# Token tile loop of a local and latent attention kernel: the transposed sum and the output projection moved later in TensorE's round, the latent scores placed between the two maxima on DVE

## The chip, the cores and the metric

The kernel runs on 8 cores of one Trainium2 chip; each core computes its own 2048 tokens, and no core waits for another. The time is that of the slowest core in microseconds (us) of device time. PE is TensorE (PEld its weight loads), DVE is VectorE, ACT is ScalarE, POOL is GpSimd, SP is SyncE, which here only issues transfers.

## The reference, cut to what matters

```
xn = layernorm(x)                                  # x: 4 x 4096 x 1024
q, k, v = split(xn @ qkv_w + qkv_b)                # 16 heads of 64
local   = softmax(q k^T / 8, causal window of 128) v
rq      = xn @ rq_w;  rk, rv from 64 pooled latents # 4 latent heads of 64
lattn   = softmax(rq rk^T / 8, earlier chunks only)
remote  = (lattn @ rv) @ rout_w
gate    = sigmoid(local @ gl_w + remote @ gr_w)    # per token and head
mixed   = gate * local + (1 - gate) * remote
attn    = mixed @ out_w + out_b
y = x + attn + ffn(xn)                             # ffn: ternary weights, 8-bit activations
```

## The kernel before, in words

Three stages follow each other, with all engines joined between them: layer norm and transposes (to about 248 us of the profiled execution), attention (to about 707 us), feed-forward (the rest). The change touches the attention stage only.

Attention is one loop over 16 token tiles of 128 tokens, with one extra pass: round `t` runs from 0 to 16. Each engine has its own program for a round, written out by hand, and executes it strictly in that order; semaphores (`wait_ge`, `then_inc`) join the engines. A round works on three tiles at once: the projections of tile `t+1` (`nxt`: keys and queries in halves, `qk_chunk`, L617; values in halves, `v_chunk`, L625; latent queries, `rq_chunk`), the scores and values of tile `t` (`now`), and the gating and output projection of tile `t-1` (`prev`).

PE writes into eight PSUM banks. `pb[0]` to `pb[3]` hold scores, `pb[4]` what is transposed, `pb[5]` the weighted values. `pb[6]` and `pb[7]` are shared by all else: the latent scores, every projection half, the transposed sum, the output projection, the remote term (L853). Each time the next writer of such a bank waits until the one before it has been copied out, by DVE or by ACT.

The steps of tile `t` that the prediction speaks of:

- `scores(t, 0)` and `scores(t, 1)` (L648 to L661), each for eight heads in two groups; DVE takes the maximum of each of four groups (`row_max`, L933), ACT the exponentials (`exps`, L1158), PE transposes them (`p_turn`, L672), DVE copies the result (`pt_copy`, L941), PE multiplies by the values (`values`, L682), ACT copies that out (`values_copy`, L1169).
- Latent scores: PE writes them to `pb[6]` (L751, L755). DVE takes their maximum (L1012) and subtracts it (L1015, semaphore `lsub`), ACT takes the exponential (L1184), DVE sums and scales them into `lpb` (L1075 to L1088, `lnorm`), PE transposes `lpb` (L813), DVE copies to `lpT` (L1100, `lt_evac`). PE may write the second half of the keys to `pb[6]` only after `lsub`.
- Gate of the tile before: small DVE operations (L1024 to L1058) with one exponential on ACT (L1189), then `m1` on DVE (L1064) and `m2` on POOL (L1236), both shown as tile `m`.
- Transposed sum: PE turns `m1` and `m2` in 128-column pieces and adds them in PSUM by accumulation (L796, L798; `mt_mm` per half). ACT copies each half into `mixT` (L1200, `mt_evac`). PE multiplies by `Wout` (L822, 8 matmuls per half, `o_mm`), DVE adds the residual into `obuf` (L1111, `o_evac`), POOL stores it (L1242).
- Remote term: PE multiplies `lpT` by `RVO` (L853, `r_mm`), ACT copies it to `rem` (L1215, `r_evac`), POOL adds a bias (L1247).
- `q_copy` (L895, `q_evac`) and `k_copy` (L885, `k_evac`) are the DVE copies of projection halves. The copy of the second query half stands on DVE after the maxima of groups 2 and 3.
- ACT also sums the absolute values of six pieces of feed-forward weights each round (`slab_sum`, L1148), which SP loads ahead.

Of the kernel before, what the change touches and what calls it, by code (L numbers as in the profile page):

```python
# [40 lines left out]
def build_nc():  # L41
# [107 lines left out]
    m1 = NEXT("m1", [128, D], BF16)  # L149
# [462 lines left out]
    def pe_attn(e):  # L612
# [123 lines left out]
        for t in range(NT + 1):  # L736
# [40 lines left out]
            if prev:  # L777

                e.wait_ge(m1_done, t)
                e.wait_ge(m2_done, t)  # L780
                for half in range(2):
                    if half == 0 and nxt:
                        e.wait_ge(k_evac, 2 * t + 6)
                    elif half == 0 and now:
                        e.wait_ge(lsub, t + 1)
                    elif half == 0:
                        e.wait_ge(r_evac, 2 * t)
                    elif nxt:
                        e.wait_ge(q_evac, 2 * t + 3)
                    else:  # L790
                        e.wait_ge(rq_evac, t + 2)
                    for c in range(4):
                        f = slice(512 * half + 128 * c,
                                  512 * half + 128 * c + 128)
                        dst = pb[6 + half][:, 128 * c:128 * c + 128]
                        e.matmul(dst, m1[:, f], identb[:, :],  # L796
                                 start=True, stop=False)
                        inst = e.matmul(dst, m2[:, f], identb[:, :],  # L798
                                        start=False, stop=True)
                    inst.then_inc(mt_mm, 1)  # L800
            if nxt:
                if prev:
                    e.wait_ge(mt_evac, 2 * t - 1)
                else:
                    e.wait_ge(k_evac, 2 * t + 6)
                qk_chunk(pb[6], 0, 1, t + 2).then_inc(q_mm, 1)
# [9 lines left out]
            if prev:  # L816
                e.wait_ge(mt_evac, 2 * t)
                for half in range(2):
                    if half == 1 and nxt:
                        e.wait_ge(q_evac, 2 * t + 4)  # L820
                    for kk in range(8):
                        inst = e.matmul(pb[7 - half][:, :], mixT[:, kk, :],  # L822
                                        Wout[:, kk,
                                             512 * half:512 * half + 512],
                                        start=(kk == 0), stop=(kk == 7))
                    inst.then_inc(o_mm, 1)
# [4 lines left out]
            if nxt:  # L831
                if prev:
                    e.wait_ge(o_evac, 2 * t - 1)
                else:
                    e.wait_ge(q_evac, 2 * t + 3)
                v_chunk(pb[7], 0, t + 2).then_inc(v_mm, 1)
            if now:
                e.wait_ge(ex_done, 4 * t + 4)
                e.wait_ge(pt_evac, 4 * t + 3)
                p_turn(t, 3)  # L840
                e.wait_ge(a_evac, 4 * t + 2)
                values(t, 2)
                for half in range(2):
                    if half == 0 and prev:
                        e.wait_ge(o_evac, 2 * t)
                    elif half == 0:
                        e.wait_ge(q_evac, 2 * t + 4)
                    elif nxt:
                        e.wait_ge(v_evac, 2 * t + 5)
                    else:  # L850
                        e.wait_ge(o_evac, 2 * t - 1)
# [5 lines left out]
                    inst.then_inc(r_mm, 1)  # L857
            if nxt:
# [23 lines left out]
    def dve_attn(e):  # L882
# [120 lines left out]
        for t in range(NT + 1):  # L1003
# [3 lines left out]
            if now:  # L1007
                row_max(t, 0)
                row_max(t, 1)
# [8 lines left out]
                                op=Alu.subtract).then_inc(lsub, 1)  # L1018
            if nxt:
# [76 lines left out]
            if now:  # L1096
                e.wait_ge(lt_mm, t + 1)
                if prev:
# [3 lines left out]
                              ).then_inc(lt_evac, 1)  # L1102
            if prev:
# [4 lines left out]
                for half in range(2):  # L1108
# [3 lines left out]
                                    in0=pb[7 - half][:, :],  # L1112
# [581 lines left out]
```

## Time and profile before

| | us |
|---|---|
| median of the runs | 1555.59 (1555.51 to 1557.63) |
| the profiled execution, its own time | 1558.93 |
| its span on core 0, the slowest | 1557.0 |
| spans of the eight cores | 1538.7 to 1557.0 |
| PE busy on core 0 | 1177.6 (76% of the span) |
| DVE busy | 727.5 (47%) |
| ACT busy | 606.7 (39%) |
| POOL busy | 207.9 (13%) |

All rows and times of the profile are those of core 0 in one execution, counted from the start of its span. A row of a timeline gives the start, the time from the first start to the last end of a run of equal instructions, and in brackets how long the engine had been idle and whose work ended the idle time. Instructions of PE and DVE overlap a little with their successors, so the distance from start to start is less than the length shown.

### The profile page before, as it was taken

How to read it: one execution, taken by the hardware profiler on the slowest of the kernel's cores; microseconds unless marked ns; L12 is line 12 of the kernel's file. 1: busy time of each engine (PE TensorE's matmuls, PEld its weight loads, DVE VectorE, ACT ScalarE, POOL GpSimd, SP SyncE). 2: the span in 40 equal slices, each digit the busy share in tenths (PEclk: the TensorE clock that was granted, in tenths of full speed). 3: DMA queues.
4: the chain of work that ended last, by engine and by line, in shares of the span. 5: the costliest groups of instructions: out<-in, count | busy, mean ns of one | idle time of the engine just before them, and what ended most of it. 6: DMA issues, size and time to landing. Idle time of an engine off the chain costs nothing.

```text
span 1557.0 us, 24575 instructions; the slowest of 8 cores (1538.7 to 1557.0 us)
## 1 busy us (share of the span) xinstructions
PE 1177.6 (76%) x9088; PEld 654.9 (42%) x9088; DVE 727.5 (47%) x1247; ACT 606.7 (39%) x929; POOL 207.9 (13%) x143
## 2 busy tenths in 40 slices
PE   2222247888888888852666429999999999999987
PEld 1111026566666666630222114444444444444443
DVE  4443456666676767652445533344333333334411
ACT  2433223556565565653666671222222221222200
POOL 3451150322223222220000000000000000000000
PEclk9655559999999999986888759999999999999988
DMA  7759821545546445437677660111111100110010
GB/s 177 193 133 184 191 68 42 163 125 151 171 126 182 146 140 174 125 121 243 230 236 245 215 208 1 34 35 35 35 34 35 35 20 16 34 35 28 28 51 31
DMA packets 44819, 174.10 MB, mean 112 GB/s; under 512 B 5664, under 2 KB 7968, under 8 KB 38560
## 3 DMA queue, kind: packets, MB, share of 16 engines
q1 hardware_dynamic: 34272, 141.08, 30.5%
q0 software_dynamic: 10432, 31.46, 8.2%
q8 instruction: 75, 1.23, 0.3%
q14 instruction: 40, 0.33, 0.1%
HBM read 162.03 MB, written 20.97 MB: 118 GB/s over the span
## 4 chain that ended last, share of the span: by engine, by line
PE 60%; DVE 12%; issue 9%; DMA 8%; ACT 7%; POOL 3%; SPq 0%; DVEq 0%; POOLq 0%; ACTq 0%
PE psum L1478 13%; PE psum L1480 13%; PE psum L1491 7%; PE psum L1493 7%; PE psum L617 5%; ACT slab L1322 4%; PE psum L625 4%; PE psum L822 4%; DVE m L1064 3%; DMA xq_scr<-xqt 3%; POOL xb L501 2%; DMA slab<-wu_l 2%; PE psum L1465 2%; DMA xb<-x_other 1%; DVE smax L933 1%
## 5 line engine op out<-in xcount | busy, mean ns | idle before, releaser
L1478 PE MATMUL psum<-WG,XQ 128*128 128x512 fp8e4 x1024 | 400.2, 391 | 73.3 <-DVE H L1394 45.4
L1480 PE MATMUL psum<-WU,XQ 128*128 128x512 fp8e4 x1024 | 399.4, 390 | 0.0
L1331 ACT ACTIVATE sg_sb<-psum,gsc 128x512 f32<-128x512 f32 x128 | 86.7, 684 | 481.8 <-PE psum L1478 481.8
L1491 PE MATMUL psum<-WD,xh 128*128 128x512 fp8e4 x512 | 197.8, 386 | 6.4 <-DVE yb L1424 6.4
L1493 PE MATMUL psum<-WD,xh 128*128 128x512 fp8e4 x512 | 197.8, 386 | 0.0
L1478 PEld LDWEIGHTS psum<-WG,XQ 128*128 128x128 bf16 x1024 | 102.7, 100 | 201.6 <-issue 90.8
L1394 DVE SCALAR_TENSOR_TENSOR H<-psum,usc,sg_sb 128x512 f32<-128x512 f32 x128 | 95.9, 749 | 194.2 <-ACT sg_sb L1331 194.2
L617 PE MATMUL psum<-XN,Wqkv 128*128 128x128 bf16 x2112 | 135.9, 225 | 51.8 <-DVE lsf L1015 25.1
L1480 PEld LDWEIGHTS psum<-WU,XQ 128*128 128x128 bf16 x1024 | 102.4, 100 | 123.8 <-issue 12.6
L617 PEld LDWEIGHTS psum<-XN,Wqkv 128*128 128x128 bf16 x2112 | 127.1, 101 | 57.4 <-issue 57.0
L1383 DVE TENSOR_SCALAR xh<-psum 128x1024 bf16<-128x1024 f16 x64 | 41.3, 686 | 220.9 <-PE psum L1465 220.9
L1322 ACT ACTIVATE slab<-slab,wsc 128x2048 int16<-128x2048 f32 x48 | 118.8, 2553 | 28.1 <-DMA slab<-wg_l 24.0
L1158 ACT ACTIVATE P<-psum,smax 128x256 bf16<-128x256 f32 x256 | 100.8, 484 | 57.3 <-DVE smax L933 57.3
L1523 POOL DMA_DIRECT2D y<-yb x16 | 8.5, 532 | 837.9 <-DVE yb L1424 837.9
L1148 ACT ACTIVATE slabA<-slabA 128x1024 f32<-128x1024 f32 x96 | 102.1, 1088 | 0.0
L1399 DVE TENSOR_REDUCE hmax<-H 128x1 f32<-128x512 f32 x128 | 87.8, 686 | 13.9 <-DVE H L1394 0.9
L933 DVE TENSOR_REDUCE smax<-psum 128x4 f32<-128x1024 f32 x64 | 75.3, 1219 | 12.7 <-PE psum L661 12.7
L1491 PEld LDWEIGHTS psum<-WD,xh 128*128 128x128 bf16 x512 | 50.8, 99 | 69.4 <-issue 11.0
L1493 PEld LDWEIGHTS psum<-WD,xh 128*128 128x128 bf16 x512 | 50.8, 99 | 62.5 <-issue 4.2
L456 PE MATMUL psum<-identb,xnb 128*128 128x128 bf16 x136 | 14.8, 276 | 81.0 <-ACT xnb L426 54.1
L625 PE MATMUL psum<-Wqkv,XN 128*128 128x512 bf16 x272 | 63.9, 379 | 7.0 <-ACT rem L1215 7.0
L1339 ACT ACTIVATE H<-H,sh_t 128x1024 f32<-128x1024 f32 x64 | 68.0, 1136 | 2.9 <-DVE sh_t L1415 2.9
(164 smaller groups left out, 1460.2 us busy)
## 6 DMA issues: line engine op xcount, KB each, us to landing
slabA<-wg_l SPq DMA_DIRECT2D x32, 512.0 KB, 6.0
slabA<-wu_l SPq DMA_DIRECT2D x32, 512.0 KB, 6.9
slabA<-wd_l SPq DMA_DIRECT2D x32, 512.0 KB, 6.4
slab<-wg_l SPq DMA_DIRECT2D x16, 1024.0 KB, 7.3
slab<-wu_l SPq DMA_DIRECT2D x16, 1024.0 KB, 8.5
slab<-wd_l SPq DMA_DIRECT2D x16, 1024.0 KB, 7.7
xb<-x_own SPq DMA_DIRECT2D x16, 512.0 KB, 11.2
xb<-x_other SPq DMA_DIRECT2D x16, 512.0 KB, 11.3
```

Source lines behind the costliest of these rows:

```text
L617: inst = e.matmul(bank[:, 128 * oc:128 * oc + 128], Wqkv[:, kk, c0:c0 + 128], XN[:, j, kk, :], start=(kk == 0), stop=(kk == 7))
L625: inst = e.matmul(bank[:, :], XN[:, j, kk, :], Wqkv[:, kk, c0:c0 + 512], start=(kk == 0), stop=(kk == 7))
L933: e.tensor_reduce(out=smax[:, g % 2, :], in_=s_view(g % 2), axis=AX.XY, op=Alu.max, negate=True).then_inc(mx_done, 1)
L1148: e.activation(out=slabA[:, idx % 4, :], in_=slabA[:, idx % 4, :], func=AFT.Abs, accum_out=absS[:, idx:idx + 1]).then_inc(abs_done, 1)
L1158: inst = e.activation(out=P[:, g % 2, i, :].rearrange("p (b j) -> p b j", b=2), in_=s_view(g % 2)[:, i, :, :], func=AFT.Exp, bias=smax[:, ...
L1322: e.activation(out=slab_ints(idx), in_=slab[:, idx % 4, :], func=AFT.Copy, scale=wsc[:, mat:mat + 1]).then_inc(slab_round, 1)
L1394: e.scalar_tensor_tensor(out=hp, in0=pb[2 + i % 2][:, :], scalar=usc[:, t:t + 1], in1=sg_sb[:, i % 2, :], op0=Alu.mult, op1=Alu.mult).then ...
L1399: e.reduce_max(hmax[:, 8 * t + nt:8 * t + nt + 1], hp, axis=AX.X, apply_absolute_value=True).then_inc(hmax_ready, 1)
L1478: gi = e.matmul(bg[:, :], XQ[:, t % 4, kk, :], WG[:, kk, sl], start=(kk == 0), stop=(kk == 7))
L1480: ui = e.matmul(bu[:, :], XQ[:, t % 4, kk, :], WU[:, kk, sl], start=(kk == 0), stop=(kk == 7))
L1491: e.matmul(pd[:, 0:512], xh[:, k % 2, kc, :], WD[:, kc, 0:512], start=(kc == 0), stop=(kc == 31))
L1493: inst = e.matmul(pd[:, 512:1024], xh[:, k % 2, kc, :], WD[:, kc, 512:1024], start=(kc == 0), stop=(kc == 31))
```

## The change

On PE the transposed sum of tile `t-1` leaves its place ahead of the second query half. It now stands after the transposes of `lpb`, its first half in `pb[7]` after the first query half has been copied out, its second half in `pb[6]` after the second has. The output projection moves from before `p_turn(t, 2)` to after the first value half, its halves in `pb[6]` and `pb[7]`. The remote term follows it directly, and `p_turn(t, 3)` and `values(t, 2)` come after that. On DVE the latent maximum and subtraction stand between `row_max(t, 0)` and `row_max(t, 1)`, and the two additions into `obuf` behind `pt_copy(t, 2)` and the first `v_copy`. On ACT the two `mixT` copies stand behind `exps(t, 2)` and `values_copy(t, 1)`, and `values_copy(t, 2)` behind the two `rem` copies. Nothing is added or removed; only order, banks and the waits that belong to them differ.

```diff
--- before.py
+++ after.py
@@ -774,35 +774,8 @@
                 e.wait_ge(a_evac, 4 * t)
                 values(t, 0)
                 scores(t, 1)
-            if prev:
-
-                e.wait_ge(m1_done, t)
-                e.wait_ge(m2_done, t)
-                for half in range(2):
-                    if half == 0 and nxt:
-                        e.wait_ge(k_evac, 2 * t + 6)
-                    elif half == 0 and now:
-                        e.wait_ge(lsub, t + 1)
-                    elif half == 0:
-                        e.wait_ge(r_evac, 2 * t)
-                    elif nxt:
-                        e.wait_ge(q_evac, 2 * t + 3)
-                    else:
-                        e.wait_ge(rq_evac, t + 2)
-                    for c in range(4):
-                        f = slice(512 * half + 128 * c,
-                                  512 * half + 128 * c + 128)
-                        dst = pb[6 + half][:, 128 * c:128 * c + 128]
-                        e.matmul(dst, m1[:, f], identb[:, :],
-                                 start=True, stop=False)
-                        inst = e.matmul(dst, m2[:, f], identb[:, :],
-                                        start=False, stop=True)
-                    inst.then_inc(mt_mm, 1)
             if nxt:
-                if prev:
-                    e.wait_ge(mt_evac, 2 * t - 1)
-                else:
-                    e.wait_ge(k_evac, 2 * t + 6)
+                e.wait_ge(k_evac, 2 * t + 6)
                 qk_chunk(pb[6], 0, 1, t + 2).then_inc(q_mm, 1)
             if now:
                 e.wait_ge(pt_evac, 4 * t + 2)
@@ -814,47 +787,69 @@
                 e.transpose(bank[:, 128:256], lpb[:, 128:256],
                             identb[:, :]).then_inc(lt_mm, 1)
             if prev:
-                e.wait_ge(mt_evac, 2 * t)
+
+                e.wait_ge(m1_done, t)
+                e.wait_ge(m2_done, t)
                 for half in range(2):
-                    if half == 1 and nxt:
+                    if half == 0 and nxt:
+                        e.wait_ge(q_evac, 2 * t + 3)
+                    elif half == 0:
+                        e.wait_ge(rq_evac, t + 2)
+                    elif nxt:
                         e.wait_ge(q_evac, 2 * t + 4)
-                    for kk in range(8):
-                        inst = e.matmul(pb[7 - half][:, :], mixT[:, kk, :],
-                                        Wout[:, kk,
-                                             512 * half:512 * half + 512],
-                                        start=(kk == 0), stop=(kk == 7))
-                    inst.then_inc(o_mm, 1)
+                    elif now:
+                        e.wait_ge(lsub, t + 1)
+                    else:
+                        e.wait_ge(r_evac, 2 * t)
+                    for c in range(4):
+                        f = slice(512 * half + 128 * c,
+                                  512 * half + 128 * c + 128)
+                        dst = pb[7 - half][:, 128 * c:128 * c + 128]
+                        e.matmul(dst, m1[:, f], identb[:, :],
+                                 start=True, stop=False)
+                        inst = e.matmul(dst, m2[:, f], identb[:, :],
+                                        start=False, stop=True)
+                    inst.then_inc(mt_mm, 1)
             if now:
                 e.wait_ge(ex_done, 4 * t + 3)
                 e.wait_ge(lt_evac, t + 1)
                 p_turn(t, 2)
             if nxt:
                 if prev:
-                    e.wait_ge(o_evac, 2 * t - 1)
+                    e.wait_ge(mt_evac, 2 * t - 1)
                 else:
                     e.wait_ge(q_evac, 2 * t + 3)
                 v_chunk(pb[7], 0, t + 2).then_inc(v_mm, 1)
-            if now:
-                e.wait_ge(ex_done, 4 * t + 4)
-                e.wait_ge(pt_evac, 4 * t + 3)
-                p_turn(t, 3)
-                e.wait_ge(a_evac, 4 * t + 2)
-                values(t, 2)
+            if prev:
+                e.wait_ge(mt_evac, 2 * t)
                 for half in range(2):
-                    if half == 0 and prev:
-                        e.wait_ge(o_evac, 2 * t)
+                    if half == 1 and nxt:
+                        e.wait_ge(v_evac, 2 * t + 5)
+                    for kk in range(8):
+                        inst = e.matmul(pb[6 + half][:, :], mixT[:, kk, :],
+                                        Wout[:, kk,
+                                             512 * half:512 * half + 512],
+                                        start=(kk == 0), stop=(kk == 7))
+                    inst.then_inc(o_mm, 1)
+            if now:
+                for half in range(2):
+                    if prev:
+                        e.wait_ge(o_evac, 2 * t - 1 + half)
                     elif half == 0:
                         e.wait_ge(q_evac, 2 * t + 4)
-                    elif nxt:
+                    else:
                         e.wait_ge(v_evac, 2 * t + 5)
-                    else:
-                        e.wait_ge(o_evac, 2 * t - 1)
                     for pair in range(2):
                         inst = e.matmul(pb[6 + half][:, :], lpT[:, pair, :],
                                         RVO[:, pair,
                                             512 * half:512 * half + 512],
                                         start=(pair == 0), stop=(pair == 1))
                     inst.then_inc(r_mm, 1)
+                e.wait_ge(ex_done, 4 * t + 4)
+                e.wait_ge(pt_evac, 4 * t + 3)
+                p_turn(t, 3)
+                e.wait_ge(a_evac, 4 * t + 2)
+                values(t, 2)
             if nxt:
                 e.wait_ge(r_evac, 2 * t + 1)
                 v_chunk(pb[6], 1, t + 2).then_inc(v_mm, 1)
@@ -1006,7 +1001,6 @@
             prev = t >= 1
             if now:
                 row_max(t, 0)
-                row_max(t, 1)
                 e.wait_ge(ls_mm, t + 1)
                 lsc = pb[6][:, 0:256].rearrange("p (h l) -> p h l", h=4)
                 e.tensor_reduce(out=lm[:, :], in_=lsc, axis=AX.X,
@@ -1016,6 +1010,7 @@
                                 in1=lm[:, :].unsqueeze(2).broadcast_to(
                                     [128, 4, 64]),
                                 op=Alu.subtract).then_inc(lsub, 1)
+                row_max(t, 1)
             if nxt:
                 k_copy(pb[7], 0, t + 2)
             if prev:
@@ -1100,6 +1095,10 @@
                 e.tensor_copy(lpT[:, :, :].rearrange("p a n -> p (a n)"),
                               pb[4].bitcast(BF16)[:, 0:256]
                               ).then_inc(lt_evac, 1)
+            if now:
+                pt_copy(t, 2)
+            if nxt:
+                v_copy(pb[7], 0, t + 2)
             if prev:
                 k = t - 1
                 e.wait_ge(xadd, t)
@@ -1109,13 +1108,9 @@
                     e.wait_ge(o_mm, 2 * k + half + 1)
                     sl = slice(512 * half, 512 * half + 512)
                     e.tensor_tensor(out=obuf[:, k % 2, sl],
-                                    in0=pb[7 - half][:, :],
+                                    in0=pb[6 + half][:, :],
                                     in1=xres[:, k % 2, sl],
                                     op=Alu.add).then_inc(o_evac, 1)
-            if now:
-                pt_copy(t, 2)
-            if nxt:
-                v_copy(pb[7], 0, t + 2)
             if now:
                 pt_copy(t, 3)
             if nxt:
@@ -1192,6 +1187,9 @@
                 slab_sum(6 * t)
                 values_copy(t, 0)
                 slab_sum(6 * t + 1)
+            if now:
+                exps(t, 2)
+                values_copy(t, 1)
             if prev:
                 for half in range(2):
                     e.wait_ge(mt_mm, 2 * t - 1 + half)
@@ -1199,21 +1197,19 @@
                         e.wait_ge(o_mm, 2 * (t - 1))
                     e.copy(mixT[:, 4 * half:4 * half + 4, :].rearrange(
                         "p a n -> p (a n)"),
-                        pb[6 + half][:, :]).then_inc(mt_evac, 1)
-            if now:
-                exps(t, 2)
-                values_copy(t, 1)
+                        pb[7 - half][:, :]).then_inc(mt_evac, 1)
+            if now:
                 exps(t, 3)
                 slab_sum(6 * t + 2)
                 slab_sum(6 * t + 3)
                 slab_sum(6 * t + 4)
-                values_copy(t, 2)
                 if prev:
                     e.wait_ge(m2_done, t)
                 for half in range(2):
                     e.wait_ge(r_mm, 2 * t + half + 1)
                     e.copy(rem[:, 512 * half:512 * half + 512],
                            pb[6 + half][:, :]).then_inc(r_evac, 1)
+                values_copy(t, 2)
                 values_copy(t, 3)
                 slab_sum(6 * t + 5)
```

## Rows read from the trace of the kernel before

**Rows 1.** The page: the granted TensorE clock in 40 equal slices.

```profile
PEclk9655559999999999986888759999999999999988
```

**Rows 2.** Windows: stretch, then its length, busy us by engine (instructions), clock, DMA.

```profile
279.88:668.05 388.17, 333.93 (x4414) 244.14 (x4410) 263.68 (x463) 228.22 (x532) 100.70 (x57) 0.99 0.51 152
391.85:419.34 27.49, 23.63 (x319) 17.22 (x316) 18.79 (x34) 16.27 (x38) 7.20 (x5) 1.00 0.51 150
529.28:558.39 29.11, 25.24 (x319) 18.77 (x316) 18.98 (x34) 16.50 (x38) 7.19 (x5) 0.94 0.43 147
668.05:707.50 39.45, 21.39 (x167) 12.34 (x163) 22.78 (x43) 17.40 (x41) 8.11 (x6) 0.78 0.26 76
```

**Rows 3.** Timeline, PE, one round: start, us, instruction, [idle before, releaser].

```profile
395.12 1.95 PE L617 MATMUL psum<-XN,Wqkv 128*128 128x128 bf16 x32 [1.36 <-DVE lsf L1015]
...
400.78 0.62 PE L661 MATMUL psum<-k_fm,q_fm 64*128 64x128 bf16 x16
402.80 0.22 PE L796 MATMUL psum<-identb,m 128*128 128x128 bf16 x1 [1.40 <-DVE m L1064]
...
404.57 1.95 PE L617 MATMUL psum<-XN,Wqkv 128*128 128x128 bf16 x32 [0.72 <-ACT mixT L1200]
...
406.60 0.22 PE L813 MATMUL psum<-identb,lpb 128*128 128x128 bf16 x1
...
406.71 3.62 PE L822 MATMUL psum<-Wout,mixT 128*128 128x512 bf16 x16
410.16 0.61 PE L672 MATMUL psum<-identb,P 128*128 128x128 bf16 x8
410.61 1.89 PE L625 MATMUL psum<-Wqkv,XN 128*128 128x512 bf16 x8
...
413.02 1.02 PE L853 MATMUL psum<-RVO,lpT 128*128 128x512 bf16 x4
414.44 1.89 PE L625 MATMUL psum<-Wqkv,XN 128*128 128x512 bf16 x8 [0.39 <-ACT rem L1215]
```

**Rows 4.** Timeline, DVE, the same round.

```profile
391.75 2.36 DVE L933 TENSOR_REDUCE smax<-psum 128x4 f32<-128x1024 f32 x2 [0.85 <-PE psum L661]
394.02 0.42 DVE L1012 TENSOR_REDUCE lm<-psum 128x4 f32<-128x256 f32 x1
394.54 0.42 DVE L1015 TENSOR_TENSOR lsf<-psum,lm 128x256 f32<-128x256 f32 x1
...
397.17 0.69 DVE L885 TENSOR_TENSOR k_fm<-psum,qkb 128x512 bf16<-128x512 f32 x1 [0.87 <-PE psum L617]
...
399.49 2.94 DVE L1064 TENSOR_TENSOR m<-AVs,ga 128x1024 bf16<-128x1024 f32 x1 [0.17 <-DVE ga L1058]
402.36 0.68 DVE L895 SCALAR_TENSOR_TENSOR q_fm<-psum,qkb 128x512 bf16<-128x512 f32 x1
...
404.41 0.43 DVE L1088 TENSOR_TENSOR lpb<-lsf,lm 128x256 bf16<-128x256 f32 x1 [0.17 <-DVE lm L1078]
404.75 2.35 DVE L933 TENSOR_REDUCE smax<-psum 128x4 f32<-128x1024 f32 x2
407.02 0.68 DVE L895 SCALAR_TENSOR_TENSOR q_fm<-psum,qkb 128x512 bf16<-128x512 f32 x1
...
410.43 0.69 DVE L1111 TENSOR_TENSOR obuf<-psum,xres 128x512 f32<-128x512 f32 x1 [1.03 <-PE psum L822]
```

**Rows 5.** Timeline, ACT, the same round.

```profile
403.85 1.06 ACT L1200 CAST mixT<-psum 128x512 bf16<-128x512 f32 x2
406.12 1.57 ACT L1158 ACTIVATE P<-psum,smax 128x256 bf16<-128x256 f32 x4 [1.21 <-DVE smax L933]
```

**Rows 6.** Timeline, POOL, the same round.

```profile
411.66 0.59 POOL L1242 DMA_DIRECT2D attn_scr<-obuf  x1 [10.31 <-DVE obuf L1111]
```

**Rows 7.** Windows: two stretches in which the granted clock is half.

```profile
542.50:545.90 3.40, 3.40 (x37) 3.28 (x35) 2.65 (x3) 1.75 (x5) 0.00 (x0) 0.50 0.50 157
256.00:262.00 6.00, 5.07 (x48) 5.10 (x49) 2.51 (x5) 4.52 (x12) 0.00 (x0) 0.50 0.07 9
```

## The prediction

> **What bounds the kernel now.** I first read the page for the granted clock: in the slices of the attention loop it is nine tenths or more, with one small dip in them [rows 1]. Then the windows, cut from one round's latent scores to the next: fourteen rounds with all three tiles in flight take 388.17 us, 27.73 each; a round with the full clock takes 27.49, and one in which the clock fell takes 29.11 [rows 2]. 14 x 27.49 is 384.9, so the remaining 3.3 us are two rounds of the second kind at 1.62 each. Last I read the timeline of one full-clock round on each engine. PE is busy 23.63 us of it; its idle time is four waits: 1.36 for the latent subtraction, 1.40 for `m1`, 0.72 for `mixT`, 0.39 for `rem` [rows 3]. That sums to 3.87, and the loop is a chain that passes between PE and DVE. The reader is to see that every one of these waits has a long DVE queue behind it: from the first maxima at 391.75 to the second query copy that starts at 407.02, DVE stands still only once, 0.87 us ahead of the second key copy [rows 4].
>
> **The change part by part.** I work in the times of that round (full clock), with distances from start to start. From the rows: a projection half and the step before the next, 1.78; eight transposes 0.45 (410.16 to 410.61), so four pairs of the transposed sum 0.44; the projection 3.45 for both halves (406.71 to 410.16), 1.72 for one; the remote term four matmuls of the same width, 0.43 for each half; values 0.25 [rows 3]. From PE's end to a DVE start 0.10 (395.12 + 1.95 = 397.07, copy at 397.17), from a DVE end to PE 0.16 (394.54 + 0.42 = 394.96, PE at 395.12) [rows 3, 4].
>
> *Latent scores between the maxima.* Two maxima take 394.02 - 391.75 = 2.27, one 1.14 [rows 4]. The subtraction ends 1.14 earlier, at 393.82, and the second key half starts at 393.98, not 395.12: 1.14 of the 1.36 go. The second maximum ends no later than the pair "maximum, subtraction" did in sum, so ACT's exponentials of group 1 aren't late. DVE's order up to the second key copy has the same content and ends at 396.30 (397.17 - 0.87 [rows 4]); the keys are there at 396.04, so the whole of the 0.87 goes. From here on DVE runs 0.87 earlier, and without a gap.
>
> *Transposed sum moved.* PE reaches its old place 1.14 earlier, at 401.33 - 1.14 = 400.20, and the second query half starts at once: the 1.40 and the 0.72 are gone from there. It ends at 401.98. Now the next things are late. `values(t, 1)` needs the second `pt_copy`, which stands on DVE behind `m1` and a query copy: 402.36 + 0.60 + 0.68 - 0.87 = 402.77 [rows 4], PE at 402.93, a wait of 0.95. Values end at 403.18; `lpb` ends at 404.41 + 0.43 - 0.87 = 403.97 [rows 4], PE at 404.13, a wait of 0.95 again. Two small transposes (0.11), then the first half of the sum, to 404.68. Its second half needs `pb[6]`, that is the second query copy, which stands behind the maxima of groups 2 and 3: 407.02 + 0.68 - 0.87 = 406.83 [rows 4], PE at 406.99. This wait is 2.31 us, and nothing else is queued that PE could do: behind it stand `p_turn(t, 2)`, the value half, the projection and the remote term. Before, when that copy ended (407.70), the sum and 1.0 us of the projection (from 406.71 [rows 3]) were done; now half the sum, 0.44, and all 3.45 of the projection stand behind it.
>
> *Tail of the round.* From 406.99: half of the sum 0.44, transposes 0.45, value half 1.72, projection 3.45: 413.05. First remote half to 413.48. The second needs `pb[7]` after the second `obuf` addition: the projection's last matmul ends 413.22, the addition 0.10 + 0.69 later (its length from 410.43 [rows 4]) at 414.01, PE at 414.17: a wait of 0.69. Second half 0.43, transposes 0.45, values 0.25: the last value half starts at 415.30. Before it started at 414.44 [rows 3]. The round is 0.86 longer; what follows is unchanged.
>
> ACT has slack for its moves: exponentials of group 2 from 406.12 - 0.87 = 405.25 [rows 5], then `values_copy`, then the first `mixT` half by 407.5 (PE asks for it at 407.88) and the second at 408.25 (asked for at 409.60); both casts together are 1.06 [rows 5]. They push the exponentials of group 3 by some 0.4, needed only at 414.60. The copies are priced at nothing because they lie beside the value half; without it the second would cost about 0.6. Nothing issues more DMAs. POOL's store and SP's next residual load wait for the second `obuf` addition, at 414.01 instead of 411.12, and SP's weight pieces stand behind that load. POOL had idled 10.31 us ahead of the store [rows 6], and the pieces are first used next round, over ten microseconds later; so nothing there, and up to the 3 us of the shift per round if that cover were gone.
>
> *The clock.* In the round that took 29.11, the clock was half over 3.40 us, all of it dense PE work [rows 7], right after the waits for `m1` and `mixT`; it cost 1.62. So the idle pattern of before, 2.12 us in two waits close together, was already at the edge: it lowered the clock in two rounds of fourteen. The new round has 0.95 + 0.95 + 2.31 = 4.21 us within five, with 0.8 of work between (3.7 as the profile counts idle time, since it lets each burst end some 0.17 later than my distances do). I expect a fall in every round, with dense work behind it from 406.99 to 413.48. Its price has no row for this pattern. Bounds: nothing, if the clock holds; and, for a long spell, the row after the opening round's wait, at half clock over 6.00 us with 5.07 busy [rows 7], half of 5.07 = 2.5, or 3.0 if all six are dense. Part of a spell falls into the idle time, where it is free. I take 2.0, between 1.62 and 2.5, as the pattern lies between those of the two rows.
>
> Here a rule of the Trainium skill speaks the other way ("TensorE: Matmul & The Clock Gate", "Why this matters for your kernels"): short gaps between bursts leave the clock up, and only one gap longer than any of this round brings it down. By it the clock holds and the time is that of the second case below. The trace doesn't agree: gaps of 1.40 and 0.72 brought it down twice.
>
> *The sum.* Round: 27.49 + 0.86 + 2.0 = 30.35, against 27.73: +2.62, x 14 = +36.7. The opening round gains part of its longer latent wait (about -1). The last tile and the extra pass, 39.45 us [rows 2], lose about +1, as there too the projection comes later behind the maxima: together 0, within 2. The feed-forward stage just starts later. So +36.7: 1595.6 against the profiled execution's own 1558.93 (its span 1557.0 and 1.9 around it). That execution lay 3.3 above the median of the runs, 1555.59; against the median it is 1592.
>
> **The rivals.**
> A (likeliest): as above, 1592. With spells at 1.2 and 3.0 a round it is 14 x 1.8 = +25 to 14 x 3.6 = +51, so 1580 to 1606.
> B: the order costs what I work out, but the clock holds as before or nearly so. For it: twelve rounds of fourteen held. Against: twice the idle time in one place. 14 x (28.35 - 27.73) = +9: 1564. If only some rounds fall, up to 1580.
> C (faster): the second query copy is not late for the transposed sum, so the 2.31 wait isn't there, and the waits removed are simply won. Then the round is 28.35 - 2.31 = 26.04, 14 x -1.69 = -24: 1532. It decides if that wait is below 1.69 with a full clock. For it: PE had 3.48 us of waits that the change takes away. Against: DVE's queue from 396.30 to that copy holds no gap to shorten, and its instruction lengths repeat.
> D: waits move and the sum is what it was: 1556. That needs the wait at 1.69 and the clock held, both.
> E: a longer spell each round than I allow, or instructions that take longer in the new neighbourhood, above 1606.
>
> **How the numbers follow.** A 0.70, B 0.15, C 0.06, D 0.04, E 0.05. The predicted time is A's. For the range I take B's end at the bottom and A's nearly whole: 1565 to 1604. It leaves out C, D, E and a little of A and B, about 0.2; both signs don't share it, so no range beside it. About 0.2% (3 us) is what a measurement of this kernel can tell from no change. Faster by over that: C, 0.06. Within: D, 0.04. Slower: A, B and E, 0.90.
>
> **What in the profile would show it.** The wait for `lsf` ahead of the second key half about 0.2 where it was 1.36. No wait ahead of the second query half. New PE waits, as the profile counts them: for `PT` near 0.8 ahead of values, for `lpb` near 0.8, for `q_fm` near 2.1 ahead of the second half of the sum, for `obuf` near 0.5 ahead of the second remote half. DVE without a gap from the first maxima to the second query copy, and then idle under the projection. Full-clock rounds of 28.35, if there are any; most near 30 with half clock from the sum on. I am wrong in the mechanism if PE isn't idle ahead of the second half of the sum, and in the size if the clock stays up.

## The result and the profile after

The change makes the kernel slower: median 1596.69 us of four runs (1593.44 to 1599.29) against 1555.59 before, ratio 1.0259 with a 95% interval of 1.0228 to 1.0290. The forecast was 1592, the range 1565 to 1604. The profiled execution took 1594.48, its slowest core is now core 6 with a span of 1592.6. (Some runs of the kernel before and of the experiments fell in a slower state of a die; ratios and medians leave them out.)

The page's row of the granted clock, in 40 slices, against [rows 1]: where the attention loop had one dip it has many.

```profile
PEclk9655579889989988976698858999999999999988
```

The windows of core 6, cut at the latent scores as in [rows 2]: the opening round, the fourteen full rounds, one of them, and the last tile with the extra pass.

```profile
241.12:270.80 29.68, 21.94 (x286) 17.47 (x284) 18.28 (x30) 16.17 (x36) 3.93 (x2) 0.88 0.35 108
270.80:700.93 430.13, 367.21 (x4386) 259.53 (x4411) 265.00 (x463) 231.01 (x532) 99.39 (x57) 0.89 0.44 134
424.47:455.18 30.71, 26.23 (x318) 18.55 (x316) 18.91 (x33) 16.48 (x38) 7.00 (x5) 0.89 0.46 145
700.93:743.02 42.09, 24.52 (x165) 13.96 (x163) 21.41 (x43) 17.70 (x41) 9.52 (x6) 0.68 0.27 97
```

The fourteen rounds take 430.13 us, 30.72 each, where they took 27.73; the clock of a round is 0.89 on average. Over all eight cores the 112 full rounds have a mean of 30.36 us, against 27.70 before: 2.66 longer, and 14 x 2.66 is 37 us. The round isn't the same everywhere. On core 2, whose span is the shortest (1571.5), a round without any half clock stands next to one with a short spell:

```profile
300.28:328.54 28.26, 24.05 (x320) 17.36 (x316) 18.91 (x33) 16.56 (x38) 6.98 (x5) 1.00 0.50 162
328.54:358.47 29.93, 25.65 (x319) 18.33 (x316) 18.99 (x33) 16.48 (x38) 7.14 (x5) 0.94 0.44 131
```

So the new order costs 28.26 at full clock, 29.93 with a short spell of half clock, and 30.72 with a long one. Of the 112 rounds 11 are shorter than 29, 22 lie near 30 and 79 above 30.4. On core 6 all fourteen are long.

One round of core 6 on PE, in the form of [rows 3]; its start at 424.47 answers to 391.57 there, and line numbers are those of the changed kernel:

```profile
426.88 1.95 PE L617 MATMUL psum<-XN,Wqkv 128*128 128x128 bf16 x32 [0.23 <-DVE lsf L1009]
...
433.10 1.96 PE L617 MATMUL psum<-XN,Wqkv 128*128 128x128 bf16 x32
435.84 0.40 PE L682 MATMUL psum<-vext,PT 128*128 128x66 bf16 x8 [0.79 <-DVE PT L936]
436.93 0.22 PE L786 MATMUL psum<-identb,lpb 128*128 128x128 bf16 x1 [0.69 <-DVE lpb L1083]
...
439.80 0.27 PE L808 MATMUL psum<-identb,m 128*128 128x128 bf16 x1 [1.92 <-DVE q_fm L890]
...
440.60 1.06 PE L672 MATMUL psum<-identb,P 128*128 128x128 bf16 x8
441.88 3.15 PE L625 MATMUL psum<-Wqkv,XN 128*128 128x512 bf16 x7 [0.22 <-issue]
444.87 3.62 PE L829 MATMUL psum<-Wout,mixT 128*128 128x512 bf16 x16
448.33 0.59 PE L843 MATMUL psum<-RVO,lpT 128*128 128x512 bf16 x2
449.44 0.59 PE L843 MATMUL psum<-RVO,lpT 128*128 128x512 bf16 x2 [0.51 <-DVE obuf L1110]
...
450.56 1.89 PE L625 MATMUL psum<-Wqkv,XN 128*128 128x512 bf16 x7
```

The wait for `lsf` fell from 1.36 to 0.23. The second query half (433.10) starts without a wait. Four waits are new, each with the releaser that was named: 0.79 for `PT`, 0.69 for `lpb`, 1.92 for `q_fm`, 0.51 for `obuf`. The transposes of group 2 and the value half run at half clock: 3.15 for 7 matmuls at 441.88, where 8 took 1.89. The projection is at full clock again, 3.62 as before.

DVE in the same round, against [rows 4]:

```profile
424.64 1.23 DVE L928 TENSOR_REDUCE smax<-psum 128x4 f32<-128x1024 f32 x1 [0.85 <-PE psum L661]
...
426.31 0.42 DVE L1009 TENSOR_TENSOR lsf<-psum,lm 128x256 f32<-128x256 f32 x1
426.65 1.22 DVE L928 TENSOR_REDUCE smax<-psum 128x4 f32<-128x1024 f32 x1
...
429.12 0.69 DVE L880 TENSOR_TENSOR k_fm<-psum,qkb 128x512 bf16<-128x512 f32 x1
...
431.45 2.94 DVE L1059 TENSOR_TENSOR m<-AVs,ga 128x1024 bf16<-128x1024 f32 x1 [0.17 <-DVE ga L1053]
...
436.36 0.42 DVE L1083 TENSOR_TENSOR lpb<-lsf,lm 128x256 bf16<-128x256 f32 x1 [0.17 <-DVE lm L1073]
436.71 2.35 DVE L928 TENSOR_REDUCE smax<-psum 128x4 f32<-128x1024 f32 x2
438.97 0.68 DVE L890 SCALAR_TENSOR_TENSOR q_fm<-psum,qkb 128x512 bf16<-128x512 f32 x1
...
448.60 0.69 DVE L1110 TENSOR_TENSOR obuf<-psum,xres 128x512 f32<-128x512 f32 x1 [1.03 <-PE psum L829]
```

Latent subtraction at 426.31, the second maximum behind it, and the second key copy at 429.12 with no wait ahead of it: from 424.64 to the end of the second query copy (439.65) DVE has no gap but the small ones of 0.17 that it had before. That stretch is 15.01 us, where it was 15.95 (391.75 to 407.70).

ACT's exponentials of group 2 and the second `mixT` copy, against [rows 5], and POOL's store, against [rows 6]:

```profile
438.07 1.57 ACT L1153 ACTIVATE P<-psum,smax 128x256 bf16<-128x256 f32 x4 [2.17 <-DVE smax L928]
...
440.90 0.59 ACT L1198 CAST mixT<-psum 128x512 bf16<-128x512 f32 x1 [0.50 <-PE psum L810]
```

```profile
449.83 0.60 POOL L1238 DMA_DIRECT2D attn_scr<-obuf  x1 [16.52 <-DVE obuf L1110]
```

The second copy waits 0.50 for the second half of the sum and is done at 441.49, long before the projection at 444.87 asks for it. The store stands idle longer ahead of it, 16.52 for 10.31, and nothing waits for it.

The stretch of half clock in this round, against [rows 7]:

```profile
438.50:445.20 6.70, 5.18 (x25) 3.10 (x27) 2.04 (x4) 6.20 (x16) 0.00 (x0) 0.52 0.06 23
```

6.70 us at 0.52, of which 5.18 are PE work. The fall comes while PE waits for `q_fm`, and the half clock reaches through the second half of the sum, the transposes and the value half to the start of the projection.

### The profile page after: what moved, and what is told of

It reads as the page before. It is cut to its first block, busy times and chain, and to the rows that moved or that the text cites. A ratio compares the mean times of both kernels' runs of the same rounds, so it can differ in the third digit from the quotient of the medians.

```text
span 1592.6 us, 24541 instructions; the slowest of 8 cores (1571.5 to 1592.6 us)
## 1 busy us (share of the span) xinstructions
PE 1213.2 (76%) x9054; PEld 670.9 (42%) x9088; DVE 727.6 (46%) x1247; ACT 609.7 (38%) x929; POOL 208.1 (13%) x143
## 4 chain that ended last, share of the span: by engine, by line
PE 57%; DVE 12%; issue 12%; DMA 7%; ACT 7%; POOL 3%; DVEq 1%; SPq 0%; POOLq 0%; ACTq 0%
PE psum L1474 13%; PE psum L1476 12%; PE psum L1487 7%; PE psum L1489 7%; PE psum L625 5%; PE psum L829 4%; ACT slab L1318 4%; DVE smax L928 3%; DMA xq_scr<-xqt 2%; POOL xb L501 2%; ACT P L1153 2%; PE psum L1461 2%; DMA slab<-wu_l 2%; PE psum L672 1%; PE psum L617 1%
## 5 line engine op out<-in xcount | busy, mean ns | idle before, releaser
L617 PE MATMUL psum<-XN,Wqkv 128*128 128x128 bf16 x2112 | 132.4, 222 | 24.7 <-POOL rvz L1220 16.2
L617 PEld LDWEIGHTS psum<-XN,Wqkv 128*128 128x128 bf16 x2112 | 123.4, 100 | 29.7 <-issue 27.9
L625 PE MATMUL psum<-Wqkv,XN 128*128 128x512 bf16 x241 | 80.1, 479 | 4.7 <-issue 3.3
```

The source lines that it names most:

```text
L617: inst = e.matmul(bank[:, 128 * oc:128 * oc + 128], Wqkv[:, kk, c0:c0 + 128], XN[:, j, kk, :], start=(kk == 0), stop=(kk == 7))
L625: inst = e.matmul(bank[:, :], XN[:, j, kk, :], Wqkv[:, kk, c0:c0 + 512], start=(kk == 0), stop=(kk == 7))
```

## The experiments

All are compared with the kernel before in the same session. Rounds are again cut from one latent score to the next.

**One part alone: the latent scores.**

```diff
                 row_max(t, 0)
-                row_max(t, 1)
                 e.wait_ge(ls_mm, t + 1)
...
                                 op=Alu.subtract).then_inc(lsub, 1)
+                row_max(t, 1)
```

> The kernel before with one part of the change: the latent maximum and subtraction between row_max 0 and row_max 1. My theory (the round is a chain through DVE's queue; this part shortens it by 0.87 us, and idle PE time in one place brings the clock down): the second key half starts 1.14 earlier, the wait for m1 grows from 1.40 to about 1.67, and a full-clock round takes 27.49 - 0.87 = 26.62. 14 x -0.87 = -12 us if the clock falls as rarely as before, 1.6 us back for each further round in which it falls: 1544 to 1556. Rival (this part is what costs, since it makes the exponentials of group 1 late): the round is 27.5 or longer.

Measured: median 1548.67, ratio 0.9974 (0.9928 to 1.0021), so no clear verdict by the total. The rounds decide it. Two neighbouring ones on core 6, and PE in the second of them (the first row is its second key half, the last its second query half):

```profile
360.21:386.76 26.55, 23.52 (x318) 17.23 (x316) 18.71 (x33) 16.36 (x38) 7.20 (x5) 1.00 0.48 165
386.76:414.83 28.07, 25.04 (x317) 18.75 (x316) 18.81 (x33) 16.37 (x38) 7.19 (x5) 0.94 0.45 147
```

```profile
389.17 1.95 PE L617 MATMUL psum<-XN,Wqkv 128*128 128x128 bf16 x32 [0.23 <-DVE lsf L1014]
...
397.04 0.22 PE L796 MATMUL psum<-identb,m 128*128 128x128 bf16 x1 [1.58 <-DVE m L1064]
...
398.81 3.48 PE L617 MATMUL psum<-XN,Wqkv 128*128 128x128 bf16 x32 [0.72 <-ACT mixT L1200]
```

A full-clock round is 26.55, 0.94 shorter than before (26.62 was expected). The wait for `m` is 1.58 where it was 1.40. And in every other round the clock falls and gives 1.52 back: about half of the 112 rounds are 26.5 and half 28.1, mean 27.27 against 27.70. That is -6 us over fourteen rounds. This part of the change is a gain; the clock takes half of it.

**The other part alone: the moves on PE and ACT.** The changed kernel with the latent steps back behind both maxima:

```diff
                 row_max(t, 0)
+                row_max(t, 1)
                 e.wait_ge(ls_mm, t + 1)
...
                                 op=Alu.subtract).then_inc(lsub, 1)
-                row_max(t, 1)
```

> The changed kernel with the latent steps back behind both maxima, so the PE and ACT moves alone. My theory: DVE's second query copy ends at 407.70 in the times of the old round and not at 406.83, so the second half of the sum starts 0.87 later than in the changed kernel: a full-clock round of 28.25 + 0.87 = 29.12, a round with a long spell of half clock about 31.6; 1575 to 1610 in all, about 12 above the changed kernel if the clock falls alike. Rival (the two parts are independent of each other, and the PE move alone costs what the whole change does less the 12 us that the latent part gains elsewhere): the same direction, so the round's own rows tell it: the wait for q_fm ahead of the second half of the sum stays near 2.0 in my theory, with everything ahead of it 0.87 later.

Measured: ratio 1.0294 (1.0265 to 1.0323), median 1600.39. PE's waits in one round of core 4, and the round:

```profile
376.10 1.95 PE L617 MATMUL psum<-XN,Wqkv 128*128 128x128 bf16 x32 [1.36 <-DVE lsf L1010]
...
384.87 0.40 PE L682 MATMUL psum<-vext,PT 128*128 128x66 bf16 x8 [0.59 <-DVE PT L936]
...
388.83 0.27 PE L808 MATMUL psum<-identb,m 128*128 128x128 bf16 x1 [1.92 <-DVE q_fm L890]
```

```profile
372.56:403.38 30.82, 25.67 (x319) 18.36 (x316) 18.97 (x33) 16.48 (x38) 6.64 (x5) 0.94 0.41 137
```

The wait for `lsf` is 1.36 again, the one for `q_fm` is the same 1.92, and it ends 16.27 after the round's start (372.56 to 388.83) where in the changed kernel it ended 15.33 after: 0.94 later, 0.87 expected. Yet the round is 30.8 and not 31.6, and the kernel is some 5 us above the changed one and not 12. The clock in this round is 0.94, not 0.89: its spell is the short one. Both kernels run at 30.7 to 30.8 a round for many rounds in a row, this one on all cores, the changed one on most. Why a longer order gets the shorter spell isn't settled; that the two settle at one length suggests that the round's length and the clock's falls find a common beat. No experiment here tests that.

**The clock, by work of no use.** The changed kernel, where PE fills its waits:

```diff
+        def filler(n):
+            for i in range(n):
+                e.matmul(pb[7][:, 384:512], identb[:, :], identb[:, :],
+                         start=True, stop=True)
...
+                if prev and nxt:
+                    e.wait_ge(q_evac, 2 * t + 3)
+                    filler(10)
                 e.wait_ge(pt_evac, 4 * t + 2)
                 e.wait_ge(a_evac, 4 * t + 1)
                 values(t, 1)
+                if prev and nxt:
+                    filler(46)
                 e.wait_ge(lnorm, t + 1)
```

> The changed kernel, and PE does work of no use in its waits: 10 products of 128 columns after the second query half and 46 after values 1, into bank 7 where the first half of the sum is written afterwards; they fit into the 4.2 us of waiting at full clock. My theory (2.47 us of each round are half clock, brought by the idle time): the clock stays up, every round takes 28.25, 14 x -2.4 = -34 us against the changed kernel, so 1563 and still 7 above the kernel before. Rival (the half clock comes from the load of the chip or the die, or the round is long for another reason): the clock falls all the same, 1597 or more.

Measured: median 1563.87, ratio 1.0060 (1.0043 to 1.0076). A round of core 3:

```profile
418.78:447.02 28.24, 27.00 (x376) 20.41 (x372) 18.89 (x33) 16.51 (x38) 6.33 (x5) 1.00 0.46 147
```

28.24 at clock 1.00, and so on every core: mean 28.30 over 112 rounds. The changed kernel's own rounds without a fall take 28.26, so the added work costs nothing. 56 matmuls more per round, and the kernel is 33 us faster than the changed one by the medians, 31 by the two ratios. This parts the two prices: the order costs 0.77 a round (28.26 against 27.49 at full clock), the half clock the rest. The rival, a clock that falls for reasons outside the core's own idle time, is out.

**The wait that the prediction named.** The changed kernel with the second query copy ahead of the maxima of groups 2 and 3:

```diff
+            if nxt:
+                q_copy(pb[6], 1, t + 1)
+            if now:
                 row_max(t, 2)
                 row_max(t, 3)
-            if nxt:
-                q_copy(pb[6], 1, t + 1)
```

> The changed kernel with the second query copy ahead of the maxima of groups 2 and 3 on DVE. It removes the wait of 2.3 that the prediction named as the price. Theory A (that wait is one face of the chain through the maxima): the second half of the sum starts at about 404.7 in the old round's times, but then PE waits for the exponentials of group 2, which follow the maximum that is now 0.6 later, and starts the transposes at 407.45 where it was 407.43: the round is unchanged within 0.1, the wait of about 2.1 is now put down to ACT. Rival C of the prediction (the copy's place is the price): PE goes on at once, the full-clock round is about 26.3 and the time 1532 to 1560.

Measured: ratio 1.0298 (1.0272 to 1.0323), median 1602.39, a mean round of 30.77. PE's one long wait in a round of core 5:

```profile
386.75 1.01 PE L672 MATMUL psum<-identb,P 128*128 128x128 bf16 x8 [2.16 <-ACT P L1154]
```

The wait for `q_fm` is gone, and PE waits 2.16 for the exponentials instead, ahead of the transposes of group 2. It is the same chain under another name. The time didn't fall. It rose by about 6 us: the intervals of the two ratios overlap, but the mean round says the same, 30.77 against 30.36.

**The same with the clock held.** The last two edits together:

> The kernel with the early query copy, and PE does 10 and 46 products of no use in its waits ahead of values 1 and of the transposes of lpb. It parts order from clock in the early copy. If only the order moved a wait from DVE to ACT: rounds of 28.3 to 28.4 at full clock, 1563 to 1566 in all, the same as the changed kernel with such products. If the early copy in itself shortens the round and only the clock hid that (rival C): rounds near 26.3 and a time below 1545.

Measured: ratio 1.0116 (1.0099 to 1.0133), median 1573.38. A round of core 0:

```profile
392.97:421.68 28.71, 26.76 (x374) 20.40 (x372) 18.91 (x33) 16.39 (x38) 7.20 (x4) 1.00 0.46 149
```

28.71 at clock 1.00; 28.3 to 28.4 was expected. So the early copy in itself costs 0.45 a round, and rival C of the prediction falls with the clock taken out too: no 26.3 was hidden. Where the 0.45 arises can be read in a round of core 1 that starts at 391.63, at ACT's exponentials of group 2 and PE's first value half:

```profile
405.83 1.57 ACT L1164 ACTIVATE P<-psum,smax 128x256 bf16<-128x256 f32 x4 [2.77 <-DVE smax L938]
```

```profile
408.30 1.89 PE L625 MATMUL psum<-Wqkv,XN 128*128 128x512 bf16 x8
```

They start 14.20 and 16.67 after the round's start. In the changed kernel's full-clock round on core 2, from 300.28, they start 13.61 and 16.23 after it (313.89 and 316.51). The copy ahead of the maxima makes the exponentials 0.59 later. The value half's bank comes free with the first `mixT` copy, which stands on ACT behind these exponentials, and so it starts 0.44 later.

**What the wait needs beside it.** On top of the early copy, PE takes the first value half ahead of `p_turn(t, 2)`, and ACT copies `mixT` ahead of `exps(t, 2)`:

```diff
+            if nxt:
+                if prev:
+                    e.wait_ge(mt_evac, 2 * t - 1)
...
+                v_chunk(pb[7], 0, t + 2).then_inc(v_mm, 1)
             if now:
                 e.wait_ge(ex_done, 4 * t + 3)
                 e.wait_ge(lt_evac, t + 1)
                 p_turn(t, 2)
...
-                v_chunk(pb[7], 0, t + 2).then_inc(v_mm, 1)
```

> The kernel with the early query copy, and the work behind the wait is made independent of the exponentials: PE computes the first value half ahead of the transposes of group 2, and ACT copies mixT ahead of the exponentials of group 2. My theory: both waits of the chain (query copy and exponentials) now lie beside PE work; in the old round's times the projection starts at about 408.1 instead of 409.6, a full-clock round is 26.7 to 26.9, and with less idle time in one place the clock falls in fewer rounds: 1540 to 1560. Rival (the late projection is the cost whatever stands ahead of it): 1575 or more.

Measured: ratio 0.9993 (0.9981 to 1.0005), median 1553.09: the change's loss is undone, no more. Two rounds of core 7, the second with a fall of the clock:

```profile
390.65:417.79 27.14, 24.25 (x319) 17.20 (x315) 18.81 (x33) 16.38 (x38) 7.93 (x5) 1.00 0.46 156
611.02:639.30 28.28, 25.53 (x319) 17.62 (x315) 18.80 (x33) 16.39 (x38) 7.56 (x5) 0.94 0.44 146
```

27.14 at full clock (26.7 to 26.9 expected): PE still waits 0.43 for `mixT` ahead of the value half. On every core two to four rounds of fourteen take 28.0 or more, and the mean is 27.40, 0.30 less than before. The last tile with the extra pass takes some 3 us more than before, as it does in the changed kernel, and uses that gain up. (The longest round, 30.06 on core 7, is another thing: PE stood still for 2.08 us inside its second key half, with nothing in the profile that it waited for.)

**A third order.** The kernel before with the latent steps between the maxima; the second query half goes ahead of the sum, but the projection stays ahead of `p_turn(t, 2)`, and DVE makes the second query copy early:

```diff
+            if nxt:
+                e.wait_ge(k_evac, 2 * t + 6)
+                qk_chunk(pb[6], 0, 1, t + 2).then_inc(q_mm, 1)
             if prev:
...
-                        dst = pb[6 + half][:, 128 * c:128 * c + 128]
+                        dst = pb[7 - half][:, 128 * c:128 * c + 128]
...
-                qk_chunk(pb[6], 0, 1, t + 2).then_inc(q_mm, 1)
...
                 pt_copy(t, 1)
+            if nxt:
+                q_copy(pb[6], 1, t + 1)
```

> A third order: the kernel before with the latent steps between the maxima, the second query half ahead of the transposed sum, its copy ahead of the sums of lpb and of the maxima of groups 2 and 3, and the projection left at its old place ahead of the transposes of group 2. My theory: PE's waits ahead of it are short (0.3, 0.7, 0.6), the projection ends about 1.8 earlier than in the old round, and PE then waits about 1.1 for the copies of rem, which stand behind three weight sums on ACT: full-clock rounds of about 26.3, clock held, 14 x -1.4 = -20 us against before: 1536. Rival (any order that puts the second query half ahead of the sum is slower, since the gate of tile t-1 delays the projection): 1560 or more.

Measured: median 1535.44, ratio 0.9885 (0.9868 to 0.9901). PE's waits around the sum and ahead of the last value half, in one round of core 3:

```profile
370.81 0.22 PE L799 MATMUL psum<-identb,m 128*128 128x128 bf16 x1 [0.59 <-DVE q_fm L890]
...
372.02 0.22 PE L810 MATMUL psum<-identb,lpb 128*128 128x128 bf16 x1 [0.36 <-DVE lpb L1085]
...
380.47 1.89 PE L625 MATMUL psum<-Wqkv,XN 128*128 128x512 bf16 x8 [0.89 <-ACT rem L1210]
```

Short waits, 0.59 and 0.36, then 0.89 for `rem`. Rounds of 26.1 to 26.2 on every core, but for the first and last of the fourteen, and none that is longer by a fall of the clock; 26.3 was expected. The opening round is longer, 33.3 to 33.8 where the mean over the cores was 30.8, with a clock of 0.85 where it was 0.89; no run here tells why.

**The same, one weight sum behind the copies of `rem`.**

```diff
                 slab_sum(6 * t + 3)
-                slab_sum(6 * t + 4)
                 values_copy(t, 2)
...
                            pb[6 + half][:, :]).then_inc(r_evac, 1)
+                slab_sum(6 * t + 4)
                 values_copy(t, 3)
```

> The third order with one of the three weight sums on ACT moved behind the copies of rem. My theory: the wait for rem falls from about 1.1 to about 0.5, full-clock rounds of about 25.7, 14 x -2.0 = -29 us against before: 1528. Rival (the wait for rem is hidden by something that is next late, such as the exponentials of group 3): within 3 us of the third order without this.

Measured: median 1525.63 (1525.60 to 1527.64), ratio 0.9820 (0.9805 to 0.9835), the fastest kernel here, some 70 us below the changed one. The wait for `rem` and a round of core 5:

```profile
380.07 1.89 PE L625 MATMUL psum<-Wqkv,XN 128*128 128x512 bf16 x8 [0.39 <-ACT rem L1209]
```

```profile
359.04:384.69 25.65, 24.00 (x320) 17.30 (x316) 18.62 (x33) 16.57 (x38) 7.21 (x5) 1.00 0.47 159
```

The wait is 0.39 where it was 0.89, and the round 0.5 shorter: nothing else was late behind it.

## Why the prediction was right, point by point

**The front of the round: right.** The second key half was to start 1.14 earlier and its wait to be about 0.2; it is 0.23. DVE's 0.87 of standing still is gone, and the one part alone shortened the full-clock round by 0.94.

**The waits that take the place of the old ones: right in place, order and size.** Forecast as the profile counts them 0.8, 0.8, 2.1 and 0.5; measured 0.79, 0.69, 1.92 and 0.51. The second half of the sum was to start 15.42 after the latent scores (406.99 less 391.57) and starts 15.33 after. The full-clock round was to be 28.35 and is 28.26.

**That the wait for `q_fm` is the price: right as a place, too narrow as a cause.** The prediction said that it decides below 1.69. Taken away, it came back as a wait of 2.16 for the exponentials: both stand behind the maxima of groups 2 and 3. Rival C would have needed more than that copy: work for PE that depends on neither. With the value half in that place the full-clock round is 27.14, and in the third order, where the projection stays ahead of `p_turn(t, 2)`, it is 26.13. The third order differs from the changed kernel in more than that, and how much each difference gives isn't shown.

**The clock: the right mechanism, its size too small on the slowest core.** A fall in every round was forecast, and 101 of 112 have one (they are longer than 29). It was priced at 2.0, between 1.62 and 2.5. Short spells cost 1.67 (29.93 less 28.26), long ones 2.46 (30.72 less 28.26), and on the slowest core all are long. So its rounds grew by 14 x 2.99 = 42 us, not 36.7. Over all cores the mean was 30.36 against a forecast of 30.35. That the two agree so closely is luck: 2.0 was picked between two rows of other patterns, and the mean is made of 11 rounds without a fall, 22 near 30 and 79 above 30.4. The rule of the Trainium skill weighed there ("TensorE: Matmul & The Clock Gate", "Why this matters for your kernels"), by which gaps as short as these leave the clock up, doesn't hold for this loop: the longest single gap, 1.92, was enough, with two shorter ones ahead of it, and by filling the gaps alone the clock stayed up.

**The ends: each too small, their sum inside its bound.** They were to cancel within 2. Core 6 before, in the same windows as above:

```profile
248.08:279.04 30.96, 21.70 (x288) 17.23 (x284) 18.18 (x30) 16.17 (x36) 3.94 (x2) 0.89 0.34 103
279.04:667.17 388.13, 333.91 (x4414) 244.20 (x4410) 263.54 (x463) 228.21 (x532) 100.78 (x57) 0.99 0.49 152
667.17:706.20 39.03, 21.31 (x167) 12.34 (x163) 22.56 (x43) 17.35 (x41) 8.12 (x6) 0.78 0.20 68
```

The opening round went from 30.96 to 29.68, -1.3 for the -1 forecast; the last tile with the extra pass from 39.03 to 42.09, +3.1 for +1, with a clock of 0.68 where it was 0.78. Sum +1.8.

**The total.** Core 6 by terms: rounds +42.0 (430.13 against 388.13), ends +1.8, together 43.8. Its span grew by 40.1 (1552.5 to 1592.6), since it began the loop 7.0 earlier (241.12, not 248.08), and the feed-forward stage, which the change doesn't touch, took 3.3 longer (849.6, not 846.3). The medians differ by 41.1, where 36.7 was forecast, so 1592 was nearly 5 us low. The long spells explain about as much on core 6, 5.3 us. But the moment at which a core begins the loop differs by about 8 us between the cores of one execution, and the length of the stage behind it by 7 to 9, so how much of the 5 us is the clock isn't shown.

**The rivals.** B, the clock holds: 1564 was its time, and the kernel with the filled waits, which is that case made real, took 1563.87. In the changed kernel itself it didn't hold. C fell: the wait was there, and with it taken away the round was no shorter. D needed the clock up and the wait at 1.69; neither is so. E, above 1606, didn't come.

## What to carry to other kernels

When two engines hand a loop to and fro, write both queues in the times of one round and follow which instruction of the other queue each bank or copy waits for; a wait that is removed ahead of a long queue can come back at the queue's end, and long PE work moved behind that point starts late. An order that leaves PE idle in one place pays twice, once for the wait and again in half clock on the work behind it; here the second price was nearly three times the first (30.36 less 28.26 is 2.10 on the mean round, 28.26 less 27.49 is 0.77). Taking away the wait that the profile names isn't enough if the next thing hangs on the same queue: here the wait for `q_fm` turned into one for the exponentials, and only orders that put independent work there made the round shorter.

## What the runs showed of the hardware that was not expected

- 56 matmuls of no use in each round made the kernel 33 us faster (1563.87 against 1596.69): the clock stayed at full in all 112 full rounds.
- Rounds settle. The changed kernel and the one with the PE moves alone differ by 0.94 in their order and both run rounds of 30.7 to 30.8 on nearly all cores; the kernel with the latent part alone has rounds of 26.5 and 28.1 in turn, after the first few, on all eight cores. So the gain of a part can't be read off the total while the clock falls in the loop; a round at full clock tells it.
